# The first FFN's opening: weights prepared by column group, rows of x normalised earlier, function table loaded first, sixteen identity transposes ahead

### Which function is being tuned?

```python
def _L0_ffn_ref(x, w_gate, w_up, w_down):
    h = jax.nn.silu(x @ w_gate) * (x @ w_up)     # 256 -> 1024
    h_sparse = _sparsify_2to4(h)                 # of 4 neighbours keep the 2 largest by magnitude
    return h_sparse @ w_down                     # 1024 -> 256

x = x + 0.5 * ffn(layernorm(x))
x = x + attention(layernorm(x))                  # causal, 32 query heads, 8 key heads, head size 8, rotary
x = x + 0.5 * ffn(layernorm(x))
```

### Which lines change?

The gate and up weights of the first block are split in eight parts of one column group each (gate 0, up 0, gate 1, up 1, ...) instead of two of a whole block. PE waits for each group's own parts. DVE makes the first two low parts, normalises x, makes two more, splits the turned x, and then makes the last four. ACT does a tiny silu before all else. Of the four later weight pieces ACT keeps one (second block, gate) ahead of the first stage, and makes the other three behind the first three groups' absolute values. PE turns the identity 16 times before the first tile of x.

```diff
+    def __init__(self, nc, ctx, tag, loads, J):
         self.loads = loads
+        by_column = [(n, read[:, :, j], hi[:, :, j], lo[:, :, j]) for j in range(J)
+                     for n, (_, _, read, hi, lo) in enumerate(loads[:2])]
+        self.parts = by_column + [(n + 2, read, hi, lo) for n, (_, _, read, hi, lo) in enumerate(loads[2:])]
...
+    FIRST_PARTS = 2 * J
+    WARM = 16
...
                 for w, ps in zip((wg, wu), gu[i]):
+                    if first_loads and first:
+                        pe.wait_ge(w_loads.ready, 2 * j + (1 if w is wg else 2))
...
             pe.wait_ge(x_loads.ident_ready, 3)
+            for n in range(WARM):
+                pe.transpose(y_ps[:, n % TPC, :P], normed.ident[:], normed.ident[:])
         if not joined:
             normed.transpose(pe, 0)
-        if first_loads:
-            pe.wait_ge(w_loads.ready, 2)
         stage(0, 0, multiply=False, first=True)
         if first_loads:
-            pe.wait_ge(w_loads.ready, 4)
+            pe.wait_ge(w_loads.ready, FIRST_PARTS + 2)
...
                     act.activation(a[:, blk, j, :], h[:, blk, j, :], ACT.Abs).then_inc(abs_ready, 1)
+                if j in extra:
+                    w_loads.high_parts(act, extra[j])
...
         if first_loads:
-            w_loads.high_parts(act, 0)
-            w_loads.high_parts(act, 1)
+            act.wait_ge(normed.var_ready, 1)
+            act.activation(silu[:, 0, :TPC], normed.minus_half[:], ACT.Silu)
+            for n in range(FIRST_PARTS):
+                w_loads.high_parts(act, n)
         if not joined:
             for k in range(KT):
                 normed.high_parts(act, 0, k)
         if first_loads:
-            for n in range(2, len(w_loads.loads)):
-                w_loads.high_parts(act, n)
-        stage(0, 0, sparse=False)
+            w_loads.high_parts(act, FIRST_PARTS)
+        stage(0, 0, sparse=False, extra={j: FIRST_PARTS + 1 + j for j in range(3)} if first_loads else {})
...
             normed.statistics(dve, 0)
             if first_loads:
-                w_loads.low_parts(dve, 0)
+                for n in range(2):
+                    w_loads.low_parts(dve, n)
             normed.normalise(dve, 0)
             if first_loads:
-                w_loads.low_parts(dve, 1)
+                for n in range(2, 4):
+                    w_loads.low_parts(dve, n)
             for k in range(KT):
                 normed.low_parts(dve, 0, k)
-        stage(0, 0, sparse=False, add=False, extra={0: 2, 1: 3, 2: 4, 3: 5} if first_loads else {})
+            if first_loads:
+                for n in range(4, FIRST_PARTS):
+                    w_loads.low_parts(dve, n)
+        stage(0, 0, sparse=False, add=False, extra={j: FIRST_PARTS + j for j in range(4)} if first_loads else {})
```

More of the change, by code:

```diff
@@ L227 @@
 class WeightLoads:
-    def __init__(self, nc, ctx, tag, loads):
+    def __init__(self, nc, ctx, tag, loads, J):
         self.loads = loads
+        by_column = [(n, read[:, :, j], hi[:, :, j], lo[:, :, j]) for j in range(J)
+                     for n, (_, _, read, hi, lo) in enumerate(loads[:2])]
+        self.parts = by_column + [(n + 2, read, hi, lo) for n, (_, _, read, hi, lo) in enumerate(loads[2:])]
         self.loaded = [ctx.enter_context(nc.semaphore(f"{tag}_loaded{n}")) for n in range(len(loads))]
@@ L237, in high_parts @@
     def high_parts(self, act, n):
-        _, _, read, hi, _ = self.loads[n]
-        act.wait_ge(self.loaded[n], 16)
+        load, read, hi, _ = self.parts[n]
+        act.wait_ge(self.loaded[load], 16)
         act.activation(hi, read, ACT.Copy).then_inc(self.hi_ready, 1)
     def low_parts(self, dve, n):
-        _, _, read, hi, lo = self.loads[n]
+        _, read, hi, lo = self.parts[n]
         dve.wait_ge(self.hi_ready, n + 1)
@@ L395, in tensor @@
             pe.wait_ge(x_loads.ident_ready, 3)
+            for n in range(WARM):
+                pe.transpose(y_ps[:, n % TPC, :P], normed.ident[:], normed.ident[:])
         if not joined:
             normed.transpose(pe, 0)
-        if first_loads:
-            pe.wait_ge(w_loads.ready, 2)
         stage(0, 0, multiply=False, first=True)
         if first_loads:
-            pe.wait_ge(w_loads.ready, 4)
+            pe.wait_ge(w_loads.ready, FIRST_PARTS + 2)
         stage(0, 1, multiply=False)
         if first_loads:
-            pe.wait_ge(w_loads.ready, 6)
+            pe.wait_ge(w_loads.ready, FIRST_PARTS + 4)
         for c in range(1, CHUNKS - 1):
@@ L432, in last_high_part, with stage @@
             act.activation(hs_hi[:, BLKS - 1, j, cols], hs[:, j, cols], ACT.Copy).then_inc(hi_ready, 1)
-        def stage(c, blk, hidden=True, sparse=True, more=True):
+        def stage(c, blk, hidden=True, sparse=True, more=True, extra={}):
             for j in range(J):
@@ L465, in scalar @@
         if first_loads:
-            for n in range(2, len(w_loads.loads)):
-                w_loads.high_parts(act, n)
-        stage(0, 0, sparse=False)
+            w_loads.high_parts(act, FIRST_PARTS)
+        stage(0, 0, sparse=False, extra={j: FIRST_PARTS + 1 + j for j in range(3)} if first_loads else {})
         stage(0, 1)
         if follower:
-            act.wait_ge(w_loads.ready, len(w_loads.loads))
+            act.wait_ge(w_loads.ready, len(w_loads.parts))
             follower.high_weights(act)
@@ L665, in sync @@
         if follower:
-            sp.wait_ge(w_loads.ready, len(w_loads.loads))
+            sp.wait_ge(w_loads.ready, len(w_loads.parts))
     return Programs(tensor, scalar, vector, gpsimd, sync)
@@ L1784, in build @@
         ffn1 = ffn_programs(nc, ctx, "ffn1", x, (wg, wu, wd), Tiles(normed1, homes1, [[gate10, up10], [gate11, up11]], y1),
-                            first_loads=(x_loads, WeightLoads(nc, ctx, "ffn1", loads)), follower=follower)
+                            first_loads=(x_loads, WeightLoads(nc, ctx, "ffn1", loads, J)), follower=follower)
         assert kept.at <= above and usual.at <= end
```

### What does the profiler show before the change?

The page is one execution under the profiler, slowest core; times in us unless marked ns, Lnnn a source line. Parts: engine busy times, 40 slices in busy tenths (PEclk is TensorE's granted clock), DMA queues, the critical chain, the costliest instruction groups (busy, mean ns, idle before and its releaser), DMA issues.

```text
span 801.8 us, 15463 instructions
## 1 busy us (share of the span) xinstructions
PE 753.9 (94%) x5168; PEld 503.5 (63%) x5168; DVE 711.4 (89%) x1857; ACT 487.6 (61%) x949; POOL 263.2 (33%) x359
## 2 busy tenths in 40 slices
PE   4899999988999999999999999999999999999996
PEld 3687887887755444455444444444454577888876
DVE  4889999987698999999999999999994559989897
ACT  6454443321124888888888888888888634343441
POOL 1143535028732222333222233255336112433330
PEclk9999999999965999999999999999999999999999
DMA  8100000015852123432123332533322000000001
GB/s 304 50 6 1 1 1 1 1 54 187 227 165 69 27 54 76 90 72 56 39 63 75 78 76 58 129 76 82 76 63 50 11 7 1 1 27 1 27 1 52
DMA packets 23536, 48.81 MB, mean 61 GB/s; under 512 B 3777, under 2 KB 10561, under 8 KB 22945
## 3 DMA queue, kind: packets, MB, share of 16 engines
q1 hardware_dynamic: 23392, 47.76, 22.8%
q10 hardware_dynamic: 64, 0.07, 0.0%
HBM read 19.83 MB, written 14.35 MB: 43 GB/s over the span
## 4 chain that ended last, share of the span: by engine, by line
PE 63%; DVE 18%; issue 6%; POOL 5%; ACT 5%; DMA 1%; PEld 1%; ACTq 0%; PEldq 0%; SPq 0%; DVEq 0%; POOLq 0%
PE att_o_ps L1403 18%; PE att_s_ps L1387 16%; PE att_m_ps L1358 11%; PE ffn_y_ps L351 5%; PE ffn_gate L218 5%; PE ffn_up L218 5%; DVE ffn_h L566 3%; DVE ffn_hs L524 3%; POOL qkv_turned L859 2%; POOL qkv_parts L864 2%; PE att_m_ps L1366 1%; DVE att_scratch L1452 1%; DVE ffn_rank L510 1%; DVE ffn_pair_max L498 1%; ACT att_probs L1505 1%
## 5 line engine op out<-in xcount | busy, mean ns | idle before, releaser
L1505 ACT ACTIVATE att_probs<-att_s_ps 128x512 f32<-128x512 f32 (+1 forms) x640 | 310.7, 556 | 61.7 <-PE att_s_ps L1387 59.8
L1452 DVE CUSTOM_DVE_ANT_0 att_scratch<-att_m_ps,att_causal 128x512 bf16<-128x512 f32 (+3 forms) x512 | 221.2, 486 | 7.6 <-PE att_m_ps L1358 6.1
L1358 PE MATMUL att_m_ps<-k,q 64*128 64x512 f32 (+3 forms) x768 | 222.4, 398 | 2.6 <-DVE att_maxima L1452 1.9
L1387 PE MATMUL att_s_ps<-q,k 64*128 64x512 f32 (+3 forms) x768 | 214.0, 384 | 3.0 <-ACT att_probs L1505 1.5
L1387 PEld LDWEIGHTS att_s_ps<-q,k 64*128 64x128 f32 x768 | 120.4, 188 | 100.2 <-ACT att_probs L1505 94.0
L1455 DVE TENSOR_REDUCE att_maxima<-att_m_ps 128x1 f32<-128x512 f32 x256 | 161.9, 684 | 7.7 <-PE att_m_ps L1358 7.6
L1403 PE MATMUL att_o_ps<-att_probs,att_vs 128*32 128x512 f32 (+3 forms) x1536 | 159.0, 501 | 2.1 <-POOL att_probs L1544 1.6
L1544 POOL TENSOR_SCALAR_AFFINE_SELECT att_probs<-att_probs 128x512 f32<-128x512 f32 x128 | 80.2, 639 | 245.8 <-ACT att_probs L1505 245.8
L1358 PEld LDWEIGHTS att_m_ps<-k,q 64*128 64x128 f32 x768 | 128.1, 193 | 42.1 <-DVE att_maxima L1452 24.6
L630 POOL TENSOR_TENSOR ffn_hs_lo<-ffn_hs,ffn_hs_hi 128x512 fp32r<-128x512 f32 x48 | 76.7, 1622 | 106.3 <-ACT ffn_hs_hi L427 106.3
L454 ACT ACTIVATE ffn_a<-ffn_h 128x512 f32<-128x512 f32 x64 | 40.5, 633 | 107.1 <-DVE ffn_h L566 107.1
(11 more groups left out here) (114 smaller groups left out, 1160.5 us busy)
## 6 DMA issues: line engine op xcount, KB each, us to landing
q_rows<-qkv_parts SPq DMA_DIRECT2D x16, 512.0 KB, 3.8
q<-q_rows SPq DMA_DIRECT2D x16, 512.0 KB, 4.7
q<-q SPq DMA_DIRECT2D x16, 512.0 KB, 4.3
k_rows<-qkv_parts SPq DMA_DIRECT2D x8, 256.0 KB, 3.0
k<-k_rows SPq DMA_DIRECT2D x16, 128.0 KB, 5.1
k<-k SPq DMA_DIRECT2D x16, 128.0 KB, 4.3
q<-att_shift_t SPq DMA_DIRECT2D x128, 4.0 KB
out_num<-att_sums SPq DMA_DIRECT2D x128, 16.0 KB
```

The lines of the kernel that those rows point to most:

```text
L1358: pe.matmul(m_ps[unit_bank(n)][:, COLUMNS[m]], q[g % 2][m_lane, h, t * P:(t + 1) * P], k[g % 2][m_lane, kc * N:kc * N + cols], start=True, ...
L1387: last = pe.matmul(s_ps[n % S_BANKS][:, at:at + w], k[g % 2][s_lane, kb * P:(kb + 1) * P], q[g % 2][s_lane, h, qc * N + q0:qc * N + q0 + w ...
L1452: dve.tensor_tensor_reduce(out=scratch[bank][:, at], in0=m_ps[bank][:, at], in1=causal[:, N - n:], scale=1.0, scalar=LOWEST, op0=ALU.add, ...
L1505: act.activation(probs[u % len(probs)][:, h, SPAN[u]], s_ps[n % S_BANKS][:, SPAN[u]], ACT.Exp, scale=SCALE).then_inc(exp_done, 1)
```

### How fast was the old version?

| | |
|---|---|
| time, median of 3 runs | 803.06 us (801.48 to 805.35) |
| profiled execution | 803.51 us, span 801.8 us |
| granted TensorE clock over the span | 0.977 |
| PE busy | 753.9 us (94%) |
| DVE busy | 711.4 us (89%) |
| ACT busy | 487.6 us (61%) |
| POOL (GpSimd) busy | 263.2 us (33%) |

### Faster or slower?

The edit hardly moved the run time (-0.28%).

Over 22 runs of each, the changed kernel took 802.16 us (798.54 to 805.29) and the kernel before 804.22 us (801.48 to 807.18). The ratio is 0.9972, with a 95% interval of 0.9961 to 0.9984: 0.28% faster, or 2.25 us (1.3 to 3.1) of 804.22 (the two medians themselves lie 2.06 us apart). That is a real gain, and a small one.

A forecast was written before the change was run, and what follows sets the result against it. The opening was taken as bound by preparation, not PE, with DVE idle 6.97 us for a silu; durations laid end to end gave a gain of 2 to 3.3 us, carried to the end: 800.2 us, range 798.0 to 802.6.

The forecast's parts named there:

- A gain of 2 to 3.3 us, carried to the end: Fifth `ffn_h`, before at 33.65 us, comes 2 to 3.3 us sooner; the lead lasts to the end, total 800.2 us.
- The positions that were given for the fifth product, 30.5 to 31.6 us: Fifth `ffn_h` on DVE: near 30.5 us, or near 31.6 if PE starts with 0.63 us matmuls, not 0.40.
- The first product at 16 to 17 us: First `ffn_h` on DVE, before at 21.94 us, comes at 16 to 17 us, some 5 us sooner.
- the 1.5 that was forecast: High parts of the turned x, before at 13.03 us, could come about 1.5 us sooner.
- a TensorE that the turned identities leave no faster: PE's start: matmuls take 0.63 us in place of 0.40; the fifth `ffn_h` then comes near 31.6 us.
- Work moved, not gone: ACT's moved weight pieces delay later silus; DVE idles some 1.3 us each ahead of the second and fourth `ffn_h`.
- The way to the other side: Opening: moved ACT pieces delay each silu, PE starts cold, second block eats the gain: 803.5 us; slower overall given 0.05.

### Why was the prediction right?

**The main cause.** The change is 0.28% faster (802.16 us for 804.22, ratio 0.9961 to 0.9984) because VectorE, the engine whose queue sets the opening, gets its first product of gate and up 4.49 us sooner (17.45 us for 21.94), and has to give back 2.31 us of this while it waits for two silus that now stand behind moved weight pieces. The remaining 2.18 us at the fifth such product are still 2.38 us at the last of the first FFN, and the gain measured over 22 runs is 2.25 us (1.3 to 3.1). That the two agree so closely is in part chance: the lead in a trace moves by some tenths with the execution, and in this pair of traces it is lost again further on (below).

**A gain of 2 to 3.3 us, carried to the end.** This was forecast from the durations of the profile before, laid end to end through the four engines. (The positions that were given for the fifth product, 30.5 to 31.6 us, are 2.05 to 3.15 us ahead of its 33.65; the 3.3 is 0.15 us more than they give.) The trace of the changed kernel has 2.18 us and the times 2.25. The total of 800.2 us was forecast from the three runs of before with a median of 803.06; over 22 runs that kernel's median is 804.22. Of the 1.96 us from 800.2 to 802.16, 1.16 lie in this starting point, and the rest in a gain taken as 2.86 us. So the gain was right, and that the total fell within 798.0 to 802.6, 0.44 us below the upper end, is owed to the width of the range.

**The first product at 16 to 17 us.** It came at 17.45. The high parts of the turned x came 1.60 us sooner (11.43 us for 13.03), near the 1.5 that was forecast; the term that was too small is TensorE's start. Its twelve matmuls for the first gate and up ran almost wholly at 0.63 us a matmul, and VectorE waited 2.00 us for them. With this the fifth product came at 31.39 us, near the 31.6 that was given for a TensorE that the turned identities leave no faster.

**Work moved, not gone.** The idle times ahead of the second and fourth product were forecast at some 1.3 us each and measured at 1.29 and 1.07. The run that put all the later weight pieces back ahead of the first silu, and left the rest of the change, shows that they come from the move: its first product came 1.57 us later, both idle times were gone, and the fifth came at 30.68 us, 0.71 sooner than with the whole change (ratio to before 0.9962, 0.9945 to 0.9979). Three more traces with the moved pieces, each with one other thing altered, have it 0.19 to 0.79 us later than 30.68. So this part of the change loses some tenths of a microsecond in the opening; the total times are too close to show it.

**Which parts gain.** They don't add up, because they shorten the same wait. The figures are of single executions and hold to some tenths. The table load alone, put first in the kernel before, brought the fifth product from 33.57 to 31.78 us, of which some 0.35 us is an earlier landing of the inputs in that execution. Taken out of the changed kernel, it cost nothing (30.99 us for 31.39): with three weight pieces gone from ahead of the first silu in ScalarE's queue, the 1.28 us load fits in while VectorE waits for TensorE. The column split and the earlier normalisation, which no run took apart, are together worth 0.84 us beside the other parts: without them (and without the turned identities) the fifth product came at 32.23 us. The sixteen turned identities are worth nothing: without them it came at 31.47 us, with x landing 0.24 us later.

The Trainium skill, "ScalarE: Activation LUTs", section "What ACT_TABLE_LOAD costs", gives 1283 ns for the load and a drain of about 1380 ns on top, 2.66 us in all. The trace agrees on the load (1.28 us) and not on the drain: before, the last copy ended at 19.93 us, the load ran from 19.94, and silu began at 21.24; and the load alone was worth about 1.45 us.

**The way to the other side** was that the moved pieces delay each silu and TensorE starts slowly, so that all of the gain is eaten. Both happened. The delayed silus took back 2.31 us of 4.49; the slow start is already in the 4.49, since it put the first product at 17.45 us and not at 16 to 17. Together they did not eat the gain.

**Why the profiled executions stand the other way.** The lead (by how much the changed kernel is ahead at the same instruction), 2.38 us at the end of the first FFN, was 2.0 us at the first copy of the query and key stage (173.69 us for 175.71), and 1.1 us at the last (225.41 for 226.49). In between the changed kernel's profiled execution shows less clock:

```profile
172.00:176.00 4.00, 3.21 (x13) 2.57 (x14) 4.00 (x9) 0.63 (x1) 2.88 (x3) 0.76 0.19 73
176.00:180.00 4.00, 4.00 (x16) 3.15 (x15) 2.31 (x9) 1.71 (x3) 2.92 (x4) 0.82 0.84 308
```

The kernel before was granted 1.00 in both stretches, and also from 564 to 572 us, where the changed one had 0.82 and 0.75. There the rest of the lead goes: the same VectorE instruction starts at 569.37 us before and at 569.39 us now, after a longer wait for TensorE.

```profile
569.37 0.56 DVE L1452 CUSTOM_DVE_ANT_0 att_scratch<-att_m_ps,att_causal 128x384 bf16<-128x384 f32 x1 [0.19 <-PE att_m_ps L1358]
```

```profile
569.39 0.56 DVE L1467 CUSTOM_DVE_ANT_0 att_scratch<-att_m_ps,att_causal 128x384 bf16<-128x384 f32 x1 [1.34 <-PE att_m_ps L1373]
```

Of the six experiments' executions, five show the dip near 172 to 180 us. One of them, the kernel before with the table load alone put first, had no lead left at the end of the first FFN (149.80 us for 149.66), so that this dip does not need an earlier opening. Near 564 to 572 us three show one, all three built on the changed kernel, and neither of the two built on the kernel before. The kernel before has executions with less clock too: of 19 that were timed beside the experiments, the ten granted 0.970 to 0.972 over the span took 805.83 us in the median, and the nine granted 0.974 to 0.977 took 803.36. Whether the change makes dips more frequent stays open.

Only one execution of the kernel before was profiled, so up to 0.35 us of the 2.18 may be no more than inputs that landed sooner (4.82 us for 5.17).

### What carries over to other kernels?

Ask of an engine that waits early in a kernel not only what ends the wait, but what stands behind it in the queue of the engine that it waits for: work moved out of one wait comes back as another unless it goes where that engine is idle. Several shortcuts to one wait can be worth less together than their sum, and one of them nothing, so take one out at a time from the finished kernel before keeping all. With a change of 2 us in 800, follow a landmark through the trace and time many runs; two single profiles can stand the wrong way round.

### What did the runs show of the hardware?

TensorE's full rate, once reached, was lost again shortly after a short wait. With 44 turned identities ahead in place of 16, its products began at 0.40 us a matmul after 1.54 us of standing; at about 13.9 us, while it worked, they went to 0.63 us (granted clock 0.50, the lower of its two levels, 1.2 GHz), and they came back at 17.1 us. That the standing is what lost the rate isn't shown. The Trainium skill, "TensorE: Matmul & The Clock Gate", section "What's actually happening", says that "the default state is throttled, and activity releases the throttle"; these rows agree, as far as the start goes: with 16 identities, and 3.56 us of standing behind them, the products began at 0.63 us. The moment at which the slow matmuls ended differed by more than a microsecond between executions with the same work ahead (15.7 and 17.0 us with 16 identities), and it set the time of VectorE's first product of gate and up, which waits for them (17.00 and 17.45 us).

The granted clock of the first stretch of a trace can't be relied on. The changed kernel's row for the time of its slow products reads 1.00, while the matmuls take 0.63 us; with all later weight pieces put back ahead of the first silu, the same products, just as slow, read 0.50:

```profile
12.20:14.10 1.90, 1.90 (x5) 1.47 (x6) 1.90 (x4) 1.90 (x2) 0.00 (x0) 1.00 1.11 354
```

```profile
12.20:14.10 1.90, 1.90 (x5) 1.47 (x6) 1.90 (x4) 1.90 (x2) 0.00 (x0) 0.50 1.12 355
```

There the duration of a matmul tells the clock.

Behind a dip of the granted clock, 0.80 and 0.86 in two stretches of 5 us, one execution lost a lead of 2.22 us, as much as this change brings.
